# Another order in the prologue of a recurrence and expert kernel: whose statistics come first, which products stand in front

## The chip, the cores and the metric

The kernel runs on one core of one Trainium2 chip. A core has a matrix engine (TensorE, PE in the profile), a vector engine (VectorE, DVE), a scalar engine (ScalarE, ACT), a general one (GpSimd, POOL) and a sync engine (SP) that issues transfers. Each works through its own queue in order and waits on semaphores for the others. PE writes to PSUM, the small accumulation memory; the rest lives in SBUF. The metric is the device time of one execution in microseconds, as median of several.

## The reference, cut to what matters

x is 16 sequences of 128 tokens with 256 channels. A recurrence over time (with ctx as its values) is added to it, and then a routed feed-forward of 32 experts:

```
x = x + tanh(g_xattn) * wkv(time_decay, time_first, k=layernorm(x), v=ctx)
x = x + tanh(g_ffn) * experts(layernorm(x))

wkv, a step:  y = (e1*aa + e2*v) / (e1*bb + e2)      # e1, e2 exponentials
              aa, bb = e1b*aa + e2b*v, e1b*bb + e2b
experts:      logits = h @ gate_weight.T; probs = softmax(logits)
              combine = top 8 of 32, those under TAU dropped, normalised
              out += (silu(h @ Wg.T) * (h @ Wu.T)) @ Wd.T * combine[:, e]
```

## The kernel before

**Tiling.** Tokens go in pairs of sequences (256 tokens, pairs 0 to 7) through the recurrence and in groups of two pairs (512 tokens, 4 groups) through the experts. Inner channels of all 32 experts are cut into 24 slices of 128 (4 channels of each expert). A *unit* is one slice of one group: gate and up projection (`gate_up`), silu on ACT, product on DVE (`dve_prod`), multiplication by the routing weights (`dve_h`), a split into two halves, and the down projection (`down`). For full precision each operand is a sum of two f16 parts, high and low, and each product is three: high x high, high x low, low x high (`project`).

**The prologue.** Before group 0 can be projected, both of its pairs must go through the recurrence and two norms. Group 0's first eight units are therefore done in two halves: first on pair 0 alone (`half` 0, eight units of 2 x 6 products of 256 columns), later on pair 1 (`half` 1). The chain for one pair is: statistics of x (DVE, for pairs 2 and 3 ACT), reciprocal root on POOL (`pool_scale1`), norm (`act_norm1`), transposes on PE (`pe_keys`), exp (`act_exp`), values, scan, sums, reciprocals, mix and residual on DVE; transposes back (`pe_natural`), statistics (`dve_stats2`), root and shift on POOL (`pool_scale2`), norm (`act_norm2`), transposes (`pe_normalised`), the high part xn_hi (`act_x_high`) and the low part xn_lo (`dve_x_low`). Then the projection may start. The routing (`pe_logits`, `dve_route_logits`, `act_route_exp`, `dve_route_weights`, `dve_route_spread`) needs both pairs.

**Weights.** 24 slices come through a ring of four buffers `w_stage`. ACT makes the high part w_hi (`weight_high`), and for slices whose low part POOL makes (the table `POOL_LOWS`) it also scales the stage in place. The low part w_lo is made by POOL (`pool_weight_low`) or DVE (`dve_weight_low`), and the next slice of the ring may only be loaded after it (`load_weights`).

**What sets the order.** Nothing but the order in which each engine's block is written. Semaphores hold each step back until its inputs are there; a waiting instruction holds up all behind it on its engine. What holds the products on PE back: gate products of half-unit e wait for silu e-2 (`silu_ready`), up products for the product e-3 (`prod_ready`), as there are two and three PSUM buffers. In the loop over m, `pair_at(m, two, even, odd)` says at which m a step of pair 2, of a later even or of a later odd pair stands, and `routed_at` the same for a group's routing.

## Time and profile before

| | |
|---|---|
| time, median of 3 | 425.29 us (425.2 to 425.94) |
| the profiled execution | 425.95 us, its span 424.1 us |
| PE busy | 394.9 us, 93%, 2032 matmuls; granted clock 1.0 in the mean |
| DVE busy | 312.1 us, 74% |
| ACT busy | 206.7 us, 49% |
| POOL busy | 37.1 us, 9% |
| low part of a weight slice, on DVE (L589) | 951 ns each, 16 of them |
| the same on POOL (L446) | 1795 ns each, 8 of them |
| high part on ACT (L276), scaling of w_stage (L278) | 841 ns, 833 ns each |
| w_stage from issue to landing | 3.3 us |

Busy time is an average over stages with different limits: what bounds a stage is read from the waits in it. Times in the rows count from the span's start. The end of a matmul is modelled, some 0.16 us behind the start of the next one, so the distance from start to start gives its rate.

### The profile page before, as it was taken

What the parts mean: (1) busy time and instruction counts of PE and PEld (TensorE: products, weight loads), DVE (VectorE), ACT (ScalarE), POOL (GpSimd) and SP (SyncE); (2) the same over time, 40 slices, a digit from 0 to 9 for tenths busy, and PEclk for the clock granted to TensorE, in tenths of its full rate; (3) what the DMA queues carried; (4) which work ended last, traced back from release to release, by engine and by line L of the source; (5) the groups of instructions that cost most, each with busy time, mean ns of one, the idle gap of its engine ahead of it and who ended that gap; (6) DMA issues with size and microseconds to landing.
All of it is one profiled execution on the core that took longest, in us unless ns stands there. A gap on an engine that the chain in (4) does not pass through costs nothing.

```text
span 424.1 us, 5642 instructions
## 1 busy us (share of the span) xinstructions
PE 394.9 (93%) x2032; PEld 195.9 (46%) x2032; DVE 312.1 (74%) x566; ACT 206.7 (49%) x403; POOL 37.1 (9%) x60
## 2 busy tenths in 40 slices
PE   2059998998999999999999999999999999999996
PEld 1038853443445444444454444444444444444442
DVE  4998989999857897679566898779647554544555
ACT  5974777575657345435558245443254332233232
POOL 3450003023200000101100000100100000000000
PEclk9999999999999999999999999999999999999999
DMA  7813531236000010000000010000000010000001
GB/s 249 274 67 118 191 111 74 76 108 227 2 2 0 2 49 0 2 0 2 0 1 2 0 51 0 2 0 1 2 0 2 0 49 2 1 2 0 0 2 49
DMA packets 11452, 18.23 MB, mean 43 GB/s; under 512 B 1184, under 2 KB 7328, under 8 KB 11424
## 3 DMA queue, kind: packets, MB, share of 16 engines
q1 hardware_dynamic: 11136, 17.83, 12.5%
q8 instruction: 16, 0.26, 0.3%
q14 instruction: 12, 0.10, 0.1%
q10 hardware_dynamic: 288, 0.04, 0.1%
HBM read 15.77 MB, written 2.10 MB: 42 GB/s over the span
## 4 chain that ended last, share of the span: by engine, by line
PE 80%; DVE 12%; issue 3%; ACT 3%; DMA 1%; POOL 1%; DVEq 0%; POOLq 0%
PE ps_gate L789 26%; PE ps_acc L814 26%; PE ps_up L789 26%; DVE hidden L597 2%; DVE G L537 2%; DVE h_lo L451 2%; DVE G L526 2%; DVE w_lo L589 1%; DMA x_nat<-in_x 1%; DVE G L531 1%; PE ps_h L752 1%; PE ps_h L760 1%; ACT L347 1%; PE ps_h L770 1%; DVE st L494 1%
## 5 line engine op out<-in xcount | busy, mean ns | idle before, releaser
L347 ACT ACTIVATE hidden<-ps_gate 128x512 f32<-128x512 f32 (+1 forms) x104 | 58.5, 563 | 185.2 <-PE ps_gate L789 184.8
L597 DVE TENSOR_TENSOR hidden<-hidden,ps_up 128x512 f32<-128x512 f32 (+1 forms) x104 | 66.8, 645 | 96.7 <-PE ps_up L789 84.6
L789 PE MATMUL ps_gate<-xn_hi,w_hi 128*128 128x512 f16 (+1 forms) x208 | 75.9, 365 | 2.2 <-DVE xn_lo L550 1.6
L789 PE MATMUL ps_up<-xn_hi,w_hi 128*128 128x512 f16 (+1 forms) x208 | 76.0, 365 | 0.0
L789 PE MATMUL ps_up<-xn_lo,w_hi 128*128 128x512 f16 (+1 forms) x208 | 76.0, 365 | 0.0
L789 PE MATMUL ps_up<-xn_hi,w_lo 128*128 128x512 f16 (+1 forms) x208 | 76.0, 365 | 0.0
L789 PE MATMUL ps_gate<-xn_hi,w_lo 128*128 128x512 f16 (+1 forms) x208 | 76.0, 365 | 0.0
L789 PE MATMUL ps_gate<-xn_lo,w_hi 128*128 128x512 f16 (+1 forms) x208 | 76.0, 365 | 0.0
L814 PE MATMUL ps_acc<-h_hi,w_hi 128*128 128x512 f16 x192 | 72.8, 379 | 1.3 <-DVE h_lo L451 1.2
L814 PE MATMUL ps_acc<-h_lo,w_hi 128*128 128x512 f16 x192 | 72.8, 379 | 0.0
L814 PE MATMUL ps_acc<-h_hi,w_lo 128*128 128x512 f16 x192 | 72.8, 379 | 0.0
L451 DVE TENSOR_TENSOR h_lo<-hidden,h_hi 128x512 f16<-128x512 f32 x96 | 67.5, 703 | 0.1
L604 DVE TENSOR_TENSOR hidden<-hidden,comb 128x512 f32<-128x512 f32 x96 | 66.0, 687 | 1.2
L354 ACT CAST h_hi<-hidden 128x512 f16<-128x512 f32 x96 | 58.5, 610 | 6.3 <-DVE hidden L604 6.3
L814 PEld LDWEIGHTS ps_acc<-h_hi,w_hi 128*128 128x128 f16 x192 | 18.8, 98 | 25.4 <-DVE h_lo L451 3.5
L789 PEld LDWEIGHTS ps_up<-xn_lo,w_hi 128*128 128x128 f16 x208 | 20.5, 99 | 21.4
L789 PEld LDWEIGHTS ps_up<-xn_hi,w_lo 128*128 128x128 f16 x208 | 20.6, 99 | 21.4
L789 PEld LDWEIGHTS ps_up<-xn_hi,w_hi 128*128 128x128 f16 x208 | 20.5, 99 | 21.3
L789 PEld LDWEIGHTS ps_gate<-xn_hi,w_lo 128*128 128x128 f16 x208 | 20.5, 99 | 21.4
L789 PEld LDWEIGHTS ps_gate<-xn_hi,w_hi 128*128 128x128 f16 x208 | 20.5, 98 | 21.3 <-POOL w_lo L446 1.9
L814 PEld LDWEIGHTS ps_acc<-h_hi,w_lo 128*128 128x128 f16 x192 | 18.8, 98 | 22.7
L789 PEld LDWEIGHTS ps_gate<-xn_lo,w_hi 128*128 128x128 f16 x208 | 20.5, 99 | 18.8
(112 smaller groups left out, 353.1 us busy)
## 6 DMA issues: line engine op xcount, KB each, us to landing
w_stage<-in_weights SPq DMA_DIRECT2D x24, 384.0 KB, 3.3
x_nat<-in_x SPq DMA_DIRECT2D x8, 256.0 KB, 4.8
ctxT<-in_ctx SPq DMA_DIRECT2D x8, 256.0 KB, 4.9
xT<-in_xt SPq DMA_DIRECT2D x8, 256.0 KB, 5.4
out_y<-xT SPq DMA_DIRECT2D x8, 256.0 KB, 2.1
gate_w<-in_gate ACTq DMA_DIRECT2D x1, 32.0 KB, 2.8
par<-in_params ACTq DMA_DIRECT2D x1, 4.0 KB, 2.4
```

The lines of the kernel that those rows point to most:

```text
L347: nc.scalar.activation(hidden[:, n % HRING, columns(half)], ps_gate[:, e % 2, 0:width(half)], ACT.Silu, scale=GU_UNSCALE).then_inc(silu_re ...
L354: nc.scalar.copy(h_hi[:, n % SRING, :], hidden[:, n % HRING, :]).then_inc(hh_ready, 1)
L451: nc.vector.tensor_tensor(h_lo[:, n % SRING, :], hidden[:, n % HRING, :], h_hi[:, n % SRING, :], ALU.subtract).then_inc(hl_ready, 1)
L494: last = nc.vector.bn_stats(st_[:, i, :], src[:, i, :])
L526: ch.link(nc.vector.tensor_tensor_scan(flat(G[:, kh]), flat(lam[:, kh]), flat(F[:, p % 2, kh]), 0.0, ALU.mult, ALU.add))
L531: ch.link(nc.vector.scalar_tensor_tensor(now, now, c_in[:, kh:kh + 1], F[:, p % 2, kh, :, 1:], ALU.mult, ALU.add))
L537: ch.link(nc.vector.reciprocal(den, den))
L589: nc.vector.scalar_tensor_tensor(w_lo[:, j, :], w_stage[:, j % WRING, :], WSCALE, w_hi[:, j, :], ALU.mult, ALU.subtract).then_inc(wl_dve, 1)
L597: nc.vector.tensor_tensor(h, h, ps_up[:, e % 3, 0:width(half)], ALU.mult).then_inc(prod_ready, 1)
L604: nc.vector.tensor_tensor(h, h, comb[:, n // NJ % 2, :], ALU.mult).then_inc(h_ready, 1)
L789: last = nc.tensor.matmul(acc, w[:, j, col], xx[:, kh, tok], start=(kh == 0 and i == 0), stop=(kh == KH - 1 and i == 2))
L814: last = nc.tensor.matmul(ps_acc[:, m, :], w[:, j, col], h[:, n % SRING, :], start=(j == 0 and i == 0), stop=(j == NJ - 1 and i == 2), ski ...
```

## The change

Five things are reordered up to the eight half-units of pair 1, and nothing of what is computed changes.

- ACT takes exp of pair 0 ahead of norm one of pair 1 and of gate_hi, and norm one of pair 3 only at m = -4. Weight slices 4 to 7 are scaled in place too, since POOL makes their low parts; their places among the silus shift.
- DVE takes the statistics of pair 0 (`dve_stats2`) ahead of all work on pair 1, both scans of pair 1 behind them, xn_lo of pair 0 ahead of the sums of pair 1, and the products of units 0 and 1 among the reciprocals. It no longer makes low parts 4 to 7.
- For pair 0 POOL makes only the reciprocal root (`pool_first_scale2`), and DVE the shift nm2 (`dve_first_shift2`). Low part 2 on POOL starts with the residual of pair 0, low parts 3 to 5 with the first reciprocal of pair 1, 6 with its residual, 7 behind its scale.
- PE does the products with xn_hi of a pair's first unit in front (`first_high`) and those with xn_lo behind (`first_low`); for pair 1 the logits stand between. The transposes of pair 1 move from behind units 1 and 4 to behind units 5 and 6.
- In the loop norm two, xn_hi and xn_lo of pair 2 stand one m earlier, and POOL's waits on `sums_ready` are renumbered, since one reciprocal is no longer cut in two.

```diff
-POOL_LOWS = (0, 1, 2, 3, 11, 12, 18, 19)
+POOL_LOWS = (0, 1, 2, 3, 4, 5, 6, 7, 11, 12, 18, 19)
...
             act_norm1(act, 0)
+            act.wait_ge(u_ready, 2)
+            act_exp(act, 0)
             act_norm1(act, 1)
             nc.scalar.activation(gate_hi[:], gate_w[:], ACT.Copy, scale=WSCALE).then_inc(gates_ready, 1)
-            act.wait_ge(u_ready, 2)
-            act_exp(act, 0)
             act_exp(act, 1)
...
             act_norm1(act, 2)
-            act_norm1(act, 3)
             act_norm2(act, 0)
             act_exp(act, 2)
             act_x_high(act, 0)
             weight_high(act, 4)
+            act_silu(act, 0, 0)
             weight_high(act, 5)
-            act_silu(act, 0, 0)
+            act_silu(act, 1, 0)
+            act_silu(act, 2, 0)
             weight_high(act, 6)
-            act_silu(act, 1, 0)
+            act_silu(act, 3, 0)
             weight_high(act, 7)
...
+        def pool_first_scale2(pool):
+            pool.wait_ge(var2_ready, 1)
+            nc.gpsimd.tensor_tensor(rs2[:, 0], ve2[:, 0], halfpow[:].unsqueeze(2), ALU.pow).then_inc(rs2_ready, 1)
...
             pool_scale1(pool, ch, 2)
+            pool.wait_ge(x2_ready, 1)
+            pool_weight_low(pool, 2)
+            pool_first_scale2(pool)
             pool_scale1(pool, ch, 3)
-            pool_scale2(pool, ch, 0)
             pool.wait_ge(sums_ready, 3)
-            pool_weight_low(pool, 2)
             pool_weight_low(pool, 3)
+            pool_weight_low(pool, 4)
+            pool_weight_low(pool, 5)
+            pool.wait_ge(x2_ready, 2)
+            pool_weight_low(pool, 6)
             pool_scale2(pool, ch, 1)
+            pool_weight_low(pool, 7)
...
+        def dve_first_shift2(dve):
+            dve.wait_ge(rs2_ready, 1)
+            nc.vector.tensor_tensor(nm2[:, 0], less2[:, 0], rs2[:, 0], ALU.mult).then_inc(nm2_ready, 1)
...
             dve_residual(dve, 0)
+            dve_stats2(dve, ch, 0)
             dve_values(dve, ch, 1, 0)
+            dve_values(dve, ch, 1, 1)
+            dve_first_shift2(dve)
             dve_scan(dve, ch, 1, 0)
-            dve_stats2(dve, ch, 0)
-            dve_values(dve, ch, 1, 1)
             dve_scan(dve, ch, 1, 1)
+            dve_x_low(dve, 0)
             dve_sums(dve, ch, 1, 0)
             dve_sums(dve, ch, 1, 1)
-            dve_inverse(dve, ch, 0, slice(0, 1))
-            dve_x_low(dve, 0)
-            dve_inverse(dve, ch, 0, slice(1, PAIR))
+            dve_inverse(dve, ch, 0)
+            dve_prod(dve, 0, 0)
             dve_inverse(dve, ch, 1)
+            dve_prod(dve, 1, 0)
             dve_mix(dve, ch, 0)
             dve_mix(dve, ch, 1)
             dve_residual(dve, 1)
-            dve_prod(dve, 0, 0)
-            dve_weight_low(dve, 4)
+            dve_prod(dve, 2, 0)
             dve_stats2(dve, ch, 1)
...
+        def project_high(half, gu, acc):
+            tok = columns(half)
+            for kh in range(KH):
+                col = slice((kh * 2 + gu) * P, (kh * 2 + gu + 1) * P)
+                nc.tensor.matmul(acc, w_hi[:, 0, col], xn_hi[:, kh, tok], start=(kh == 0), stop=False)
+                nc.tensor.matmul(acc, w_lo[:, 0, col], xn_hi[:, kh, tok], start=False, stop=False)
...
+        def first_high(pe, half):
+            e = projection(0, half)
+            wait_low(pe, 0)
+            pe.wait_ge(xh_ready, half + 1)
+            if half:
+                pe.wait_ge(silu_ready, e - 1)
+            project_high(half, 0, ps_gate[:, e % 2, 0:PTOK])
+            if half:
+                pe.wait_ge(prod_ready, e - 2)
+            project_high(half, 1, ps_up[:, e % 3, 0:PTOK])
+
+        def first_low(pe, half):
+            e = projection(0, half)
+            pe.wait_ge(xl_ready, half + 1)
+            project_low(half, 0, ps_gate[:, e % 2, 0:PTOK]).then_inc(gate_done, 1)
+            project_low(half, 1, ps_up[:, e % 3, 0:PTOK]).then_inc(up_done, 1)
...
-            for n in range(OPEN):
+            first_high(pe, 0)
+            first_low(pe, 0)
+            for n in range(1, OPEN):
                 gate_up(pe, n, 0)
-                if n == 1:
+                if n == 5:
                     pe_natural(pe, 1)
-                if n == 4:
+                if n == 6:
                     pe_normalised(pe, 1)
-                if n == 6:
-                    pe.wait_ge(gate_split, 1)
-                    pe_logits(pe, 0)
-                    pe_logits(pe, 1)
+            first_high(pe, 1)
+            pe.wait_ge(gate_split, 1)
+            pe_logits(pe, 0)
+            pe_logits(pe, 1)
+            first_low(pe, 1)
```

How the instructions stand on ACT at the start of the program, before (xn1 is the result of norm one, F that of exp, of pair 0 from ps_up and of pair 1 from ps_acc):

```order
L305 ACTIVATE xn1<-x_nat,nm1,rs1 128x256 [waits nm1_ready]
L305 ACTIVATE xn1<-x_nat,nm1,rs1 128x256
L305 ACTIVATE xn1<-x_nat,nm1,rs1 128x256 [waits nm1_ready]
L305 ACTIVATE xn1<-x_nat,nm1,rs1 128x256
L372 ACTIVATE gate_hi<-gate_w 128x64
L315 ACTIVATE F<-ps_up,u_low 128x2x128 [waits kT_ready,u_ready]
L315 ACTIVATE F<-ps_up,u_low 128x2x128
L315 ACTIVATE F<-ps_acc,u_low 128x2x128 [waits kT_ready]
L315 ACTIVATE F<-ps_acc,u_low 128x2x128
```

The same place in the changed kernel:

```order
L306 ACTIVATE xn1<-x_nat,nm1,rs1 128x256 [waits nm1_ready]
L306 ACTIVATE xn1<-x_nat,nm1,rs1 128x256
L316 ACTIVATE F<-ps_up,u_low 128x2x128 [waits kT_ready,u_ready]
L316 ACTIVATE F<-ps_up,u_low 128x2x128
L306 ACTIVATE xn1<-x_nat,nm1,rs1 128x256 [waits nm1_ready]
L306 ACTIVATE xn1<-x_nat,nm1,rs1 128x256
L375 ACTIVATE gate_hi<-gate_w 128x64
L316 ACTIVATE F<-ps_acc,u_low 128x2x128 [waits kT_ready]
L316 ACTIVATE F<-ps_acc,u_low 128x2x128
```

gate_hi, which VectorE's split gate_lo waits for by `gates_ready`, moved from the fifth to the seventh row, behind an exp that waits for PE.

VectorE from the residual of pair 0 (xT) to the second scan of pair 1, before (st2, mv2, less2 and ve2 are the statistics, G the scan):

```order
L546 TENSOR_TENSOR xT<-G,xT 128x2x256 [waits xt_loaded0,dve_step]
L517 TENSOR_TENSOR F<-F,ctxT 128x2x128 [waits F_ready,ctx_loaded1]
L526 SCALAR_TENSOR_TENSOR G<-lam,F 128x516 [waits x2_ready,dve_step]
L494 BN_STATS st2<-ps_up 128x6 [waits nat_ready,dve_step]
L494 BN_STATS st2<-ps_up 128x6
L497 BN_AGGR mv2<-st2 128x2 [waits dve_step]
L497 BN_AGGR mv2<-st2 128x2
L509 TENSOR_SCALAR less2<-mv2 128x2 [waits dve_step]
L510 TENSOR_SCALAR ve2<-mv2 128x2
L517 TENSOR_TENSOR F<-F,ctxT 128x2x128 [waits F_ready,ctx_loaded1]
L526 SCALAR_TENSOR_TENSOR G<-lam,F 128x516 [waits dve_step]
```

In the changed kernel:

```order
L563 TENSOR_TENSOR xT<-G,xT 128x2x256 [waits xt_loaded0,dve_step]
L507 BN_STATS st2<-ps_up 128x6 [waits nat_ready]
L507 BN_STATS st2<-ps_up 128x6
L510 BN_AGGR mv2<-st2 128x2 [waits dve_step]
L510 BN_AGGR mv2<-st2 128x2
L522 TENSOR_SCALAR less2<-mv2 128x2 [waits dve_step]
L523 TENSOR_SCALAR ve2<-mv2 128x2
L530 TENSOR_TENSOR F<-F,ctxT 128x2x128 [waits F_ready,ctx_loaded1]
L530 TENSOR_TENSOR F<-F,ctxT 128x2x128 [waits F_ready,ctx_loaded1,dve_step]
L549 TENSOR_TENSOR nm2<-less2,rs2 128x2 [waits rs2_ready,dve_step]
L539 SCALAR_TENSOR_TENSOR G<-lam,F 128x516 [waits x2_ready]
L539 SCALAR_TENSOR_TENSOR G<-lam,F 128x516 [waits dve_step]
```

The statistics moved ahead of values and scan, and directly behind the residual, whose transposes on PE they wait for (`nat_ready`); a wait for POOL's root (`rs2_ready`) is new.

VectorE from the reciprocals of pair 1 on, before:

```order
L537 RECIPROCAL G<-G 128x128
L537 RECIPROCAL G<-G 128x2x128 [waits dve_step]
L541 SCALAR_TENSOR_TENSOR G<-G,tg 128x2x128 [waits dve_step] x2
L546 TENSOR_TENSOR xT<-G,xT 128x2x256 [waits xt_loaded1,dve_step]
L597 TENSOR_TENSOR hidden<-hidden,ps_up 128x256 [waits up_done,silu_ready]
L589 SCALAR_TENSOR_TENSOR w_lo<-w_stage,w_hi 128x768 [waits wh_ready]
L494 BN_STATS st2<-ps_h 128x6 [waits nat_ready]
```

In the changed kernel:

```order
L554 RECIPROCAL G<-G 128x2x128 [waits dve_step]
L614 TENSOR_TENSOR hidden<-hidden,ps_up 128x256 [waits up_done,silu_ready,dve_step]
L554 RECIPROCAL G<-G 128x2x128
L614 TENSOR_TENSOR hidden<-hidden,ps_up 128x256 [waits up_done,silu_ready,dve_step]
L558 SCALAR_TENSOR_TENSOR G<-G,tg 128x2x128
L558 SCALAR_TENSOR_TENSOR G<-G,tg 128x2x128 [waits dve_step]
L563 TENSOR_TENSOR xT<-G,xT 128x2x256 [waits xt_loaded1,dve_step]
L614 TENSOR_TENSOR hidden<-hidden,ps_up 128x256 [waits up_done,silu_ready]
L507 BN_STATS st2<-ps_h 128x6 [waits nat_ready]
```

Two products moved in front of the residual of pair 1 and among its reciprocals, and the third now stands between that residual and the statistics.

## Rows read from the trace of the kernel before

**Rows 1.** Windows: stretch, its length, busy us of PE, PEld, DVE, ACT, POOL, granted clock, DMA.
```profile
46.40:424.10 377.70, 372.06 (x1860) 177.78 (x1860) 273.84 (x481) 173.53 (x333) 20.83 (x31) 1.00 0.07 26
```

**Rows 2.** Timeline 6 to 10 us: start, duration, engine, line, tiles, [idle before <-releaser].
```profile
6.59 2.27 ACT L305 ACTIVATE xn<-x_nat,nm,rs 128x256 f32<-128x256 f32 x4
...
8.77 0.24 ACT L372 ACTIVATE gate_hi<-gate_w 128x64 f16<-128x64 f32 x1
...
9.00 0.84 ACT L315 ACTIVATE F<-ps_up,u_low 128x256 f32<-128x256 f32 x2
9.04 0.23 DVE L636 SCALAR_TENSOR_TENSOR gate_lo<-gate_w,gate_hi 128x64 f16<-128x64 f32 x1 [0.80 <-ACT gate_hi L372]
...
9.58 0.43 DVE L517 TENSOR_TENSOR F<-F,ctxT 128x256 f32<-128x256 f32 x1 [0.31 <-ACT F L315]
```

**Rows 3.** Timeline 19 to 29 us, from the residual of pair zero to the first projection.
```profile
19.05 0.42 POOL L432 TENSOR_SCALAR ve<-dev 128x2 f32<-128x2 f32 x1 [1.10 <-ACTq L290]
...
19.45 0.69 DVE L546 TENSOR_TENSOR xT<-G,xT 128x512 f32<-128x512 f32 x1
...
20.06 0.42 DVE L517 TENSOR_TENSOR F<-F,ctxT 128x256 f32<-128x256 f32 x1
...
20.20 1.12 PE L752 MATMUL ps_up<-ident,xT 128*128 128x128 f32 x4 [10.16 <-DVE xT L546]
...
21.78 0.76 DVE L494 BATCH_NORM_STATS2 st<-ps_up 128x6 f32<-128x256 f32 x2
...
23.18 0.79 POOL L433 TENSOR_TENSOR rs<-ve,halfpow 128x2 f32<-128x2 f32 x1
...
24.71 1.02 ACT L324 ACTIVATE xn<-ps_up,nm,rs 128x256 f32<-128x256 f32 x2 [0.51 <-POOL nm L434]
...
26.94 0.58 ACT L330 CAST xn_hi<-ps_up 128x512 f16<-128x512 f32 x1 [0.47 <-PE ps_up L760]
...
28.46 0.37 PE L789 MATMUL ps_gate<-xn_hi,w_hi 128*128 128x256 f16 x1 [1.56 <-DVE xn_lo L550]
```

**Rows 4.** Timeline, low weight parts on POOL and what DVE does beside them.
```profile
14.71 3.23 POOL L446 TENSOR_TENSOR w_lo<-w_stage,w_hi 128x768 f16<-128x768 f32 x2 [6.98 <-DVEq L536]
14.72 3.65 DVE L537 RECIPROCAL G<-G 128x256 f32<-128x256 f32 x2
...
90.81 1.54 DVE L451 TENSOR_TENSOR h_lo<-hidden,h_hi 128x512 f16<-128x512 f32 x1
```

**Rows 5.** Chain that ended last, 27 to 50 us: start, us, engine, tile, line, count.
```profile
31.18 1.28 PE ps_gate L789 x6
...
34.88 0.66 PE ps_up L789 x6
...
41.21 0.59 PE ps_h L770 x24
```

**Rows 6.** Timeline 32 to 37 us, pair one.
```profile
32.15 0.69 DVE L546 TENSOR_TENSOR xT<-G,xT 128x512 f32<-128x512 f32 x1
...
33.54 0.69 PE L752 MATMUL ps_h<-ident,xT 128*128 128x128 f32 x4
...
34.26 0.76 DVE L494 BATCH_NORM_STATS2 st<-ps_h 128x6 f32<-128x256 f32 x2 [0.21 <-PE ps_h L752]
...
35.48 0.74 DVE L597 TENSOR_TENSOR hidden<-hidden,ps_up 128x256 f32<-128x256 f32 x2
...
36.65 1.02 ACT L324 ACTIVATE xn<-ps_h,nm,rs 128x256 f32<-128x256 f32 x2
```

**Rows 7.** Timeline 41 to 48 us, the routing.
```profile
41.84 0.29 DVE L558 TENSOR_REDUCE top<-ps_h 128x4 f32<-128x128 f32 x1
...
44.20 0.31 ACT L334 ACTIVATE E<-lg 128x128 f32<-128x128 f32 x1
...
46.35 0.27 PE L789 MATMUL ps_gate<-xn_hi,w_hi 128*128 128x256 f16 x1 [0.61 <-ACT hidden L347]
...
47.19 0.75 DVE L597 TENSOR_TENSOR hidden<-hidden,ps_up 128x256 f32<-128x256 f32 x2
```

More of the change, by code:

```diff
@@ L385, in _ @@
             weight_high(act, 4)
+            act_silu(act, 0, 0)
             weight_high(act, 5)
-            act_silu(act, 0, 0)
+            act_silu(act, 1, 0)
+            act_silu(act, 2, 0)
             weight_high(act, 6)
-            act_silu(act, 1, 0)
+            act_silu(act, 3, 0)
             weight_high(act, 7)
-            act_silu(act, 2, 0)
-            act_silu(act, 3, 0)
+            act_silu(act, 4, 0)
+            act_silu(act, 5, 0)
             act_norm2(act, 1)
-            act_silu(act, 4, 0)
+            act_silu(act, 6, 0)
             act_x_high(act, 1)
-            act_silu(act, 5, 0)
-            act_silu(act, 6, 0)
             act_silu(act, 7, 0)
@@ L408, in _ @@
                     weight_high(act, OPEN + 6 + m)
+                if m == -4:
+                    act_norm1(act, 3)
                 if (g := routed_at(m, 3)) is not None:
@@ L414, in _ @@
                     act_high(act, n)
-                if (p := pair_at(m, 16, 13, 21)) is not None:
+                if (p := pair_at(m, 15, 13, 21)) is not None:
                     act_norm2(act, p)
-                if (p := pair_at(m, 17, 14, 22)) is not None:
+                if (p := pair_at(m, 16, 14, 22)) is not None:
                     act_x_high(act, p)
@@ L683, in _ @@
                     dve_route_logits(dve, ch, g)
-                if (p := pair_at(m, 18, 15, 23)) is not None:
+                if (p := pair_at(m, 17, 15, 23)) is not None:
                     dve_x_low(dve, p)
@@ L791, in project, with project_low @@
             return last
+        def project_high(half, gu, acc):
[4 more added lines that the diff above has]
+                nc.tensor.matmul(acc, w_lo[:, 0, col], xn_hi[:, kh, tok], start=False, stop=False)
+        def project_low(half, gu, acc):
+            tok = columns(half)
+            for kh in range(KH):
+                col = slice((kh * 2 + gu) * P, (kh * 2 + gu + 1) * P)
+                last = nc.tensor.matmul(acc, w_hi[:, 0, col], xn_lo[:, kh, tok], start=False, stop=(kh == KH - 1))
+            return last
+        def first_high(pe, half):
[13 more added lines that the diff above has]
+            project_low(half, 1, ps_up[:, e % 3, 0:PTOK]).then_inc(up_done, 1)
         def gate_up(pe, n, half):
@@ L796, in gate_up @@
                 wait_low(pe, n)
-            if n % NJ == 0:
-                pe.wait_ge(xl_ready, 1 if half == 0 else PAIR * (n // NJ + 1))
+            if n and n % NJ == 0:
+                pe.wait_ge(xl_ready, PAIR * (n // NJ + 1))
             if e >= 2:
@@ L850, in _ @@
                     pe_natural(pe, p)
-                if (p := pair_at(m, 17, 14, 22)) is not None:
+                if (p := pair_at(m, 16, 14, 22)) is not None:
                     pe_normalised(pe, p)
-                if (unit := projected_at(m)) is not None:
+                if m > -OPEN and (unit := projected_at(m)) is not None:
                     gate_up(pe, *unit)
```

16 lines of the change are left out of this document (6 added, 10 removed).

## The prediction

> **What bounds the kernel now.** I read the page first: TensorE (PE) is busy 93% of the span, as the table above has it. Then the view by windows: from 46.40 us to the end PE is busy 372.06 of 377.70 us [rows 1], so behind the prologue at most 5.6 us are not matmul time, and part of that is the last write. The end is therefore the start of the first projection, plus the products, plus the gaps on PE. A change of the prologue can move the start, the rate of the first products, and the gaps up to about 52 us. So I read the timeline engine by engine up to there. The reader is to see three things in it: where VectorE (DVE) starts pair zero [rows 2], how the first projection comes to start at 28.46 [rows 3], and how far behind one another the small results of pair one and of the routing lie [rows 6, 7]. The profiled execution took 425.95 us (span 424.1 and 1.85 around it), the median is 425.29; I sum on the profiled one and subtract 0.66 at the end.
>
> **Step 1, the copy gate_hi on ScalarE (ACT).** DVE splits the gate weights (gate_lo) before it touches pair zero, and the split waits for gate_hi. Now gate_hi starts at 8.77, the split at 9.04, and neither costs anything, since F of pair zero is only there for DVE at 9.58 [rows 2]. In the new order ACT does exp of pair zero first (9.00, waiting for PE's transposes as now; both halves take 0.84, so the next operation starts about 0.75 later), then norm one of pair one, then gate_hi. Four norms take 2.27, so two take 1.13: 9.75 + 1.13 = 10.88; gate_hi 0.24, gate_lo 0.23: DVE starts pair zero at 11.35 and not 9.58. That is 1.75 late. Queued behind the waiting split is all of DVE's pair zero, with PE and POOL after it. ACT itself is about 2 us late from there, since exp of pair one waits for transposes of a later xn1; its statistics of pairs two and three end near 23.4, still ahead of what it does next.
>
> **Step 2, statistics of pair zero.** The residual starts at 19.45 + 1.75 = 21.20, PE's transposes 0.75 behind it (20.20 against 19.45) and take 1.12: 21.95 to 23.07. Today DVE is in the values and the scan of pair one until 21.78, when it takes the statistics [rows 3]; in the new order it stands idle and takes them at 23.10. So the edit wins 0.4 of the 1.75, and DVE has lost 1.3 more of its own time. The last of the statistics, ve, is there 1.32 later, 24.42. POOL has by then had scale one of pair two (today it begins at 19.05, now with ACT about 21.1) and low part 2, 1.62 (two take 3.23 [rows 4]), ending about 24.3: just in time. The power takes 0.79, the product on DVE some 0.2: norm two of pair zero starts at 25.5, against 24.71. Everything from there to xn_hi keeps its distance (26.94 - 24.71 = 2.23, and 0.58 long): xn_hi is there at 28.35. Today PE waits in addition for xn_lo, 1.56 of idle before 28.46 [rows 3]; now the first eight products need xn_hi alone, and xn_lo (0.69) is ready long before they have run for 1.7. First product at 28.5, that is, no gain and no loss (bounds 28.2 to 28.9).
>
> **Step 3, the residual of pair one.** From statistics to this residual DVE needs 32.15 - 21.78 = 10.37 today. Added are: the values and the scan that stood ahead (21.78 - 20.06 = 1.72), the wait for the power and its product 0.3, 0.2 more idle before xn_lo (DVE is through with both scans at about 27.95), two products of unit 0 and 1 at 0.35 each (0.7), less 0.15 for a reciprocal that is no longer cut in two. And low parts 3, 4 and 5 now start on POOL with the first reciprocal and take 3 x 1.62 = 4.86, while DVE's two reciprocals (3.65 [rows 4]) and two products take 4.35: the mix that follows reads SBUF twice and meets the third low part. The trace has this case: h_lo at 90.81 took 1.54 beside a low part on POOL, where the residual, of the same size and form, takes 0.69 [rows 3, 4]. I take 0.5. Sum 13.6: the residual runs from 36.7 to 37.4, against 32.15. The Trainium skill, "SBUF — State Buffer", section "Who interferes with whom", says the same in general: an operation of VectorE with two SBUF inputs and one of GpSimd that reads SBUF do not overlap, and the later one waits for the whole of the other. By that rule the 0.5 is due; without it the residual would be 0.5 sooner, and as the next step shows, PE would not notice.
>
> **Step 4, PE through units 0 to 6.** Products of 256 columns go at 1.28 us for six up to 33.5 and at 0.66 for six afterwards [rows 5]: 213 ns is the rate of 1.2 GHz, 109 ns that of 2.4 GHz, while the granted clock reads 1.00 in both. I keep 24 products at the slow rate: 28.5 + 5.1 = 33.6; units 2 to 5 at 1.31 each: 38.85. There stand the transposes of pair one (the residual has been ready since 37.4). Today they start at 33.54, DVE's statistics 0.72 later, and the next product of a unit 1.22 behind the start of these [rows 6]. Now: statistics 39.6, product 40.8 to 41.2. But unit 6's second half may not start before that product (prod_ready of unit 3), and PE is there at 38.85 + 0.44 + 0.66 = 39.95: **a gap of 1.3**. Next on PE are the transposes of the normalised pair one. ACT's norm starts 36.65 - 34.26 = 2.39 after the statistics and takes 1.02 [rows 6]: 43.0. PE is there at 41.9: **1.1**. Unit 7 needs low part 7, which POOL makes only behind this pair's scale, 41.95 + 1.62 = 43.6: **0.1**.
>
> **Step 5, the routing.** Unit 7 (1.31) and eight high products (0.87) bring PE to 45.75, the logits (0.59 [rows 5]) and their drain to 46.5; DVE takes the maximum at 46.55, against 41.84. Exp follows about 0.65 later, 47.2 (an estimate from two operations of 0.29; its table is loaded by then, while today it was the table that held it until 44.20). From exp to the first product behind the second table load it is 46.35 - 44.20 = 2.15 [rows 7]: 49.35. PE is there at 48.1: **1.25**, where today it is 0.61 by the row, 0.77 counted from issue as here. DVE reaches the product of the pair's unit 0 another 5.35 after the maximum (47.19 - 41.84): 51.9, done 52.3. PE wants it at 49.35 + 1.31 + 0.66 = 51.3: **1.0**.
>
> **Sum.** 0.05 + 1.3 + 1.1 + 0.1 + 1.25 - 0.77 + 1.0 = 4.0, and 0.2 for waits under 0.1 of this kind that follow (the transposes of the routing weights, first h_lo). 425.95 + 4.2 = 430.15, less 0.66: **429.5 us**. Can the loop give it back? Its gaps are 5.6 us with the tail [rows 1], and they are waits for work that starts from the same late point; I count nothing.
>
> **Cost at nothing.** Four scalings of w_stage on ACT (0.83 each in the table): ACT waits for PE between two silus, in the new order too. Norm one of pair three goes behind m = -4: its transposes come only in the loop. Four low parts off DVE: they filled idle time there. The ring's weights arrive later, as low part 3 does; with the 3.3 to landing of the table weight 7 is there near 36, when ACT comes to it. If this cover fails, silus of units 4 and 5 slip by up to 1.
>
> **Rivals.**
> A, **faster clock**: the gap before the first product shrinks from 1.56 to about 0.6, and the slow rate may count from the transposes, ending up to 2 us sooner. Then PE meets the residual of pair one (37.4) instead of its own queue: the transposes at 37.45 and not 38.85, all behind them 1.4 sooner: 428.1. For it speaks the short gap, against it that today's five slow microseconds began with the products. The Trainium skill, "TensorE: Matmul & The Clock Gate", section "What's actually happening", has the activity monitor free-running, so that the switch need not keep its distance from the first product.
> B, **clock lost**: the gaps of 1.0 to 1.3 between 40 and 52 bring back the slow rate. 24 products at 104 ns more: 2.5, so 432.0. Against it: the gap at 46.35 left no trace in the rate behind it.
> C, **faster than before**: the loop is limited by DVE more than by PE, and DVE without four low parts (0.95 each in the table, 3.8) enters it ahead. Then up to 0.77 and some 2 us of the loop's gaps fall away: 422.5. It decides at one point: the product at 47.19 must come no later than now. Against it is Step 5, which puts it 4.7 later.
> D, **no change**: gate_hi does not hold DVE, or all waits meet cover: 425.3. The rows leave no such cover for DVE.
>
> **Chances.** Forecast 0.70 (its own range 428.4 to 431.0), A 0.12, B 0.07, C 0.07, D 0.04. A measurement of this kernel tells 0.2% (0.85 us) from nothing: faster 0.07, same 0.04, slower 0.89. The range 427.0 to 431.6 leaves out C, D and most of B.
>
> **What would show it.** DVE's first values start at 11.3 and not 9.6; statistics of pair zero stand behind an idle of 1.2; first product within 0.4 of 28.5; the residual of pair one near 36.7; gaps on PE of about 1 us before unit 6's up, the second transposes, and units 2 and 3 of the second half. I am wrong if PE runs without gaps from 28.5 to 52, or if the first product comes before 27.5.

## The result, and the profile after

The changed kernel takes 429.68 us in the median of four executions (429.34, 429.44, 429.92, 431.66), the kernel before 425.38 (four as well, 425.20 to 425.94). The ratio is 1.0108 with a 95% interval of 1.0076 to 1.0141. The prediction was 429.5, slower.

| profile | before | after |
|---|---|---|
| profiled execution, its span | 425.95, 424.1 us | 429.34, 427.5 us |
| PE busy | 394.9 us, 93% | 395.0 us, 92% |
| DVE busy | 312.1 us, 74% | 309.0 us, 72% |
| ACT busy | 206.7 us | 208.9 us |
| POOL busy | 37.1 us | 42.8 us |

PE is busy for as long in both in total, so the 3.4 us between the profiled executions are, on balance, idle time of PE. The question is where it idles. I go through the places in the order of the prediction's steps. In all timelines the columns are start, duration, engine, line, operation and tiles, and in brackets the idle time before with what ended it.

**ScalarE's first block and pair zero.** The timeline of after, 8 to 12 us, ACT and DVE:

```profile
8.97 0.84 ACT L316 ACTIVATE F<-ps_up,u_low 128x256 f32<-128x256 f32 x2 [1.33 <-PE ps_up L753]
...
10.68 0.25 ACT L375 ACTIVATE gate_hi<-gate_w 128x64 f16<-128x64 f32 x1
10.96 0.23 DVE L653 SCALAR_TENSOR_TENSOR gate_lo<-gate_w,gate_hi 128x64 f16<-128x64 f32 x1 [2.75 <-ACT gate_hi L375]
11.11 0.42 DVE L530 TENSOR_TENSOR F<-F,ctxT 128x256 f32<-128x256 f32 x1
```

DVE stands 2.75 us before gate_lo, where it stood 0.80 [rows 2]. Its first values come 1.53 later than before. From there to the first projection, all engines:

```profile
20.97 0.69 DVE L563 TENSOR_TENSOR xT<-G,xT 128x512 f32<-128x512 f32 x1
20.98 0.73 POOL L434 TENSOR_SCALAR ve<-dev 128x2 f32<-128x2 f32 x1 [1.51 <-ACTq L291]
...
22.71 1.64 POOL L453 TENSOR_TENSOR w_lo<-w_stage,w_hi 128x768 f16<-128x768 f32 x1
22.87 0.76 DVE L507 BATCH_NORM_STATS2 st<-ps_up 128x6 f32<-128x256 f32 x2 [1.21 <-PE ps_up L765]
...
24.53 0.80 POOL L441 TENSOR_TENSOR rs<-ve,halfpow 128x2 f32<-128x2 f32 x1 [0.17 <-DVE ve L523]
...
25.65 1.02 ACT L325 ACTIVATE xn<-ps_up,nm,rs 128x256 f32<-128x256 f32 x2 [1.14 <-DVE nm L549]
...
28.60 0.37 PE L811 MATMUL ps_gate<-xn_hi,w_hi 128*128 128x256 f16 x1 [0.77 <-ACT xn_hi L331]
```

The statistics start behind 1.21 us of idle, the root on POOL follows low part 2, and the first product comes at 28.60 against 28.46 [rows 3]. It waits for xn_hi now (0.77) and not for xn_lo (1.56).

**Pair one on DVE.** Mixes and residual, with the low parts that POOL makes beside them:

```profile
30.83 4.86 POOL L453 TENSOR_TENSOR w_lo<-w_stage,w_hi 128x768 f16<-128x768 f32 x3 [2.82 <-DVEq L553]
...
35.08 1.40 DVE L558 SCALAR_TENSOR_TENSOR G<-G,tg 128x256 f32<-128x256 f32 x2
36.52 0.69 DVE L563 TENSOR_TENSOR xT<-G,xT 128x512 f32<-128x512 f32 x1
...
38.90 0.76 DVE L507 BATCH_NORM_STATS2 st<-ps_h 128x6 f32<-128x256 f32 x2 [1.36 <-PE ps_h L765]
```

The residual starts 4.4 us later than at 32.15 [rows 6] and ends at 37.21. It has then been ready for 1.06 when PE comes to its transposes (38.27, shown below): DVE stands idle for 1.36 before the statistics.

**PE from the first products to the routing.** The rows of after in which PE's rate changes, the transposes of pair one (38.27), and every row in which PE idled:

```profile
31.11 0.41 PE L802 MATMUL ps_gate<-xn_hi,w_hi 128*128 128x256 f16 x1
31.32 0.30 PE L802 MATMUL ps_gate<-xn_lo,w_hi 128*128 128x256 f16 x1
31.46 0.27 PE L802 MATMUL ps_gate<-xn_hi,w_lo 128*128 128x256 f16 x1
...
37.60 0.28 PE L802 MATMUL ps_up<-xn_hi,w_hi 128*128 128x256 f16 x1 [0.30 <-DVE hidden L614]
...
38.27 0.60 PE L765 MATMUL ps_h<-ident,xT 128*128 128x128 f32 x4
...
40.60 0.28 PE L802 MATMUL ps_up<-xn_hi,w_hi 128*128 128x256 f16 x1 [0.78 <-DVE hidden L614]
...
42.38 0.66 PE L773 MATMUL ps_h<-ident,xn 128*128 128x128 f32 x4 [0.95 <-ACT xn L325]
...
48.70 0.27 PE L802 MATMUL ps_gate<-xn_hi,w_hi 128*128 128x256 f16 x1 [1.08 <-ACT hidden L348]
...
51.73 0.28 PE L802 MATMUL ps_up<-xn_hi,w_hi 128*128 128x256 f16 x1 [0.90 <-DVE hidden L614]
```

The distance between starts falls from 0.21 to 0.11 at 31.46, after about 13 slow products; in the profiled execution of before there were 24, until 33.5 [rows 5]. Behind it stand five gaps where before had one (46.35 [rows 7]). The starts of the same PE instruction in both traces show how the lateness grows and shrinks:

| place on PE | before | after | late by |
|---|---|---|---|
| first product | 28.46 | 28.60 | 0.14 |
| unit 2 of the second half | 46.35 | 48.70 | 2.35 |
| first down product | 65.11 | 69.14 | 4.03 |
| transposes of the residual of pair 3 | 104.20 | 107.58 | 3.38 |
| end of the span | 424.1 | 427.5 | 3.4 |

So from the first product to unit 2 the new kernel needs 2.21 us more, from there to the first down product 1.68 more, from there to the transposes of pair 3 0.65 less, and behind them as long as before.

The transposes of pair 3 are a place that the prediction did not look at. First before, then after, DVE and PE only:

```profile
102.21 0.69 DVE L546 TENSOR_TENSOR xT<-G,xT 128x512 f32<-128x512 f32 x1
103.42 0.69 DVE L550 TENSOR_TENSOR xn_lo<-ps_h,xn_hi 128x512 f16<-128x512 f32 x1
104.20 0.63 PE L752 MATMUL ps_h<-ident,xT 128*128 128x128 f32 x4 [1.13 <-issue]
```

```profile
104.01 0.68 DVE L567 TENSOR_TENSOR xn_lo<-ps_h,xn_hi 128x512 f16<-128x512 f32 x1
106.84 0.69 DVE L563 TENSOR_TENSOR xT<-G,xT 128x512 f32<-128x512 f32 x1
107.58 0.66 PE L765 MATMUL ps_h<-ident,xT 128*128 128x128 f32 x4 [0.17 <-DVE xT L563]
```

In before the residual is ready at 102.9, yet PE starts at 104.20, just as xn_lo of pair 2 ends (104.11). Both use the tile ps_h: `pe_natural` waits for `xl_ready`, so that the transposes don't overwrite it before xn_lo has read it. The profile puts the 1.13 down to "issue", not to DVE. In after, xn_lo of pair 2 stands one m earlier and ahead of the residual, and the wait is 0.17.

### The profile page after: what moved, and what is told of

It reads as the page before. It is cut to its first block, busy times and chain, and to the rows that moved or that the text cites. A ratio compares the mean times of both kernels' runs of the same rounds, so it can differ in the third digit from the quotient of the medians.

```text
span 427.5 us, 5645 instructions
## 1 busy us (share of the span) xinstructions
PE 395.0 (92%) x2032; PEld 194.6 (46%) x2032; DVE 309.0 (72%) x562; ACT 208.9 (49%) x407; POOL 42.8 (10%) x63
## 4 chain that ended last, share of the span: by engine, by line
PE 77%; DVE 13%; ACT 4%; issue 3%; DMA 1%; POOL 0%; DVEq 0%; ACTq 0%
PE ps_acc L859 25%; PE ps_up L802 24%; PE ps_gate L802 24%; DVE G L554 3%; DVE hidden L614 2%; DVE h_lo L458 2%; DVE w_lo L606 1%; DVE G L558 1%; ACT L348 1%; DVE G L539 1%; DMA x_nat<-in_x 1%; DVE st L507 1%; DVE G L544 1%; PE ps_h L765 1%; PE ps_h L773 1%
## 5 line engine op out<-in xcount | busy, mean ns | idle before, releaser
L802 PE MATMUL ps_up<-xn_hi,w_hi 128*128 128x512 f16 (+1 forms) x204 | 74.4, 365 | 2.0 <-DVE hidden L614 2.0
L802 PE MATMUL ps_gate<-xn_hi,w_hi 128*128 128x512 f16 (+1 forms) x204 | 74.5, 365 | 1.2 <-ACT hidden L348 1.1
L802 PE MATMUL ps_gate<-xn_lo,w_hi 128*128 128x512 f16 (+1 forms) x204 | 74.4, 365 | 0.0
L802 PE MATMUL ps_up<-xn_lo,w_hi 128*128 128x512 f16 (+1 forms) x204 | 74.3, 364 | 0.0
L802 PE MATMUL ps_up<-xn_hi,w_lo 128*128 128x512 f16 (+1 forms) x204 | 74.3, 364 | 0.0
L802 PE MATMUL ps_gate<-xn_hi,w_lo 128*128 128x512 f16 (+1 forms) x204 | 74.3, 364 | 0.0
L859 PEld LDWEIGHTS ps_acc<-h_lo,w_hi 128*128 128x128 f16 x192 | 18.8, 98 | 21.8
```

What stands on the lines that cost most here:

```text
L802: last = nc.tensor.matmul(acc, w[:, j, col], xx[:, kh, tok], start=(kh == 0 and i == 0), stop=(kh == KH - 1 and i == 2))
L859: last = nc.tensor.matmul(ps_acc[:, m, :], w[:, j, col], h[:, n % SRING, :], start=(j == 0 and i == 0), stop=(j == NJ - 1 and i == 2), ski ...
```

## The experiments

Medians are of five or more executions unless said otherwise, and "before" ran beside each group of them, at 425.54 to 425.71. The ratios are to that. After did not run again beside them, so a difference to its 429.68 carries what chips differ by, up to 0.3 us in the medians of before. Four groups of questions follow: where ScalarE's order acts, what the loop's shift gives, what PE's place for the transposes and POOL's low parts do, and what a better kernel keeps.

**ScalarE's first block, undone in after.**

```diff
-            act.wait_ge(u_ready, 2)
-            act_exp(act, 0)
             act_norm1(act, 1)
             nc.scalar.activation(gate_hi[:], ...)
+            act.wait_ge(u_ready, 2)
+            act_exp(act, 0)
```

> The changed kernel with ScalarE's first block in the old order (norm one of pairs 0 and 1, gate_hi, then exp of pair 0). Theory T1, the place of gate_hi carries 1.5 to 1.8 us of the loss through the whole program: VectorE's first values at 9.6 instead of 11.11, first product near 27.0 instead of 28.60, residual of pair one near 35.0, and the time 1.8 below the changed kernel, 427.9 us, still 2.5 above the kernel before. Rival T2, the loss is made between VectorE and PE behind the first product (late transposes of pair one) and an earlier start only lengthens the gaps there: under 0.5 gained, 429.3. Rival T3, clock: the slow rate of the first products ends at a fixed time and not with a number of products, so the earlier start brings more slow products (18 to 20 instead of 13) and 0.6 of the 1.8 is lost: 428.5.

Measured: 428.01 us, ratio to before 1.0052 (1.0038 to 1.0065). The first values start at 9.56, the residual of pair one at 34.71, the first product at 26.79. So 1.7 us are won, as T1 said. Norm two of pair zero starts at 23.83, where after has 25.65.

**The same order put into the kernel before.**

> The kernel before with only ScalarE's first block in the new order (exp of pair 0 ahead of norm one of pair 1 and of gate_hi). T1: VectorE's first values near 11.1 instead of 9.58, all behind 1.5 to 1.8 later, first product near 30.1, 427.1 us against 425.4. T2 (the lateness is absorbed by the waits behind): 425.4 to 425.8. T3, the slow rate ends at a fixed time near 31.5 to 33.5: the first product at 30.1 then sees fewer slow products and only about 1.0 is lost: 426.4.

Measured: 427.01 us, 1.0037 (1.0024 to 1.0049), 1.4 above before. The first product is at 29.93. T1 expected 1.7 and T3 1.0. The profiled execution had as many slow products as that of before (24), until 35.0 and not 33.5, so T3's idea that the slow rate ends at a fixed time is not borne out here.

**Only VectorE's wait for gate_hi taken away in after.** This asks whether the prediction named the right carrier.

```diff
-            dve.wait_ge(gates_ready, 1)
-            nc.vector.scalar_tensor_tensor(gate_lo[:], ...).then_inc(gate_split, 1)
...
             dve_residual(dve, 0)
+            dve.wait_ge(gates_ready, 1)
+            nc.vector.scalar_tensor_tensor(gate_lo[:], ...).then_inc(gate_split, 1)
```

> The changed kernel with only the split gate_lo on VectorE moved behind the residual of pair 0, so that VectorE no longer waits for gate_hi and starts its values at 9.6. Theory T1, as the prediction had it (VectorE's wait for gate_hi is what makes pair zero late): first product 1.5 sooner, near 27.0, and 428.0 us as in the run with ScalarE's old order. Rival T1b, two carriers of the same lateness: ScalarE itself is 1.7 late (exp of pair 1 at 11.99, statistics of pair 2 behind it), POOL's scale one of pair 2 waits for these and stands ahead of low part 2 and of the root of pair 0, so norm two of pair 0 still starts near 25.6 whatever VectorE does: the residual comes at 19.2, first product stays at 28.6, time 429.7, no gain.

Measured: 429.69 us, 1.0097 (1.0079 to 1.0115), six executions: 428.68, 428.79, 428.87, and 430.52, 430.73, 430.98. The upper three have a lower mean granted clock, of which more below. Against the three executions of after without it (429.34 to 429.92) the lower three are 0.65 faster from median to median, and the first product is 0.62 earlier (27.98). The timeline, DVE, POOL and ACT:

```profile
19.35 0.69 DVE L563 TENSOR_TENSOR xT<-G,xT 128x512 f32<-128x512 f32 x1
20.91 0.19 POOL L434 TENSOR_SCALAR ve<-dev 128x2 f32<-128x2 f32 x1 [3.06 <-ACTq L291]
...
21.25 0.76 DVE L507 BATCH_NORM_STATS2 st<-ps_up 128x6 f32<-128x256 f32 x2 [1.07 <-PE ps_up L765]
...
22.10 1.64 POOL L453 TENSOR_TENSOR w_lo<-w_stage,w_hi 128x768 f16<-128x768 f32 x1
...
22.33 1.43 DVE L522 TENSOR_SCALAR less<-mv 128x2 f32<-128x2 f32 x1
23.68 0.15 DVE L523 TENSOR_SCALAR ve<-mv 128x2 f32<-128x2 f32 x1
...
23.91 0.80 POOL L441 TENSOR_TENSOR rs<-ve,halfpow 128x2 f32<-128x2 f32 x1 [0.17 <-DVE ve L523]
...
25.03 1.02 ACT L325 ACTIVATE xn<-ps_up,nm,rs 128x256 f32<-128x256 f32 x2 [0.59 <-DVE nm L549]
```

The residual and the statistics of pair zero are 1.6 earlier than in after, but norm two is only 0.62 earlier. POOL has waited 3.06 for ScalarE's statistics of pair 2, then makes its scale and low part 2, and only then the root of pair zero. POOL's own order lets the root start no sooner than 23.74, when low part 2 ends. The input of the root is no sooner there either: DVE's tiny `less`, 0.17 long in the kernel with ScalarE's old order, takes 1.43 beside low part 2 and ends with it (23.76), so ve is done at 23.83. In after the same operation took 0.43, from 23.95, and also ended just behind low part 2. So ScalarE's lateness travels two ways, one over DVE's values and one over ACT's statistics and POOL's queue. With the first taken out, the second alone keeps norm two at 25.03, 1.2 of the 1.8 behind 23.83. How much the first alone would carry was not run in this kernel. T1 as the prediction told it falls, and T1b holds except for the 0.6.

**The loop's shift, undone in after and put alone into before.**

```diff
-                if (p := pair_at(m, 17, 15, 23)) is not None:
+                if (p := pair_at(m, 18, 15, 23)) is not None:
                     dve_x_low(dve, p)
```

(and the same by one for norm two and xn_hi on ACT and for the transposes on PE)

> The changed kernel with norm two, xn_hi and xn_lo of pair 2 at their old place in the loop (one m later). If this shift is what gave back 1.0 us before the transposes of pair three (natural of pair 3 at 107.58 with 0.17 of wait, 104.20 with 1.13 before), the gap comes back and the time is 1.0 higher, 430.7. Rival: the reprieve at that place comes from the products' lateness against pair three's residual, which POOL's renumbered waits or the late pair set; then the time does not change, 429.7.

> The kernel before with only the loop's shift (norm two, xn_hi and xn_lo of pair 2 one m earlier). If the shift removes the wait of 1.13 at 104.20: 424.4 us, 1.0 below the kernel before, and xn_lo of pair 2 some 2.5 us ahead of its old 103.42. Rival: no change, 425.4, the wait stays or moves to the next unit.

Measured: undone in after 431.54 us, four executions, 1.0137 (1.0121 to 1.0153); 430.58 and 431.07 without the lower clock, 1.4 above the median of after's three such executions. The shift alone in before: 424.89 us, 0.9982 (0.9973 to 0.9991), 0.75 below, over ten executions; an eleventh lasted 1315.67 us, for a reason that was not looked into. The same place as above, in before with the shift:

```profile
99.19 0.68 DVE L550 TENSOR_TENSOR xn_lo<-ps_h,xn_hi 128x512 f16<-128x512 f32 x1
...
102.02 0.69 DVE L546 TENSOR_TENSOR xT<-G,xT 128x512 f32<-128x512 f32 x1
102.77 0.44 PE L752 MATMUL ps_h<-ident,xT 128*128 128x128 f32 x2 [0.17 <-DVE xT L546]
```

xn_lo is 4.2 earlier, the transposes follow the residual at once. This part of the change is a gain of its own, and the traces give its size free of what the prologue did: from the first down product to the transposes of pair 3 the distance is 39.09 to 39.10 us in the four kernels with the old loop (before, before with ScalarE's new order, before with low parts 4 to 7 on POOL, after with the old loop) and 38.43 to 38.45 in the eight with the new one. So the shift is worth 0.65 in either kernel. Of the 1.4 in after about half is something else: the profiled execution with the old loop had some 23 slow products at its start against 13, and the medians are of two executions and three.

**The clock in the middle of the prologue.** The profiled execution of after with the old loop was one of the slower ones. Its windows (length, busy time and count of PE, PEld, DVE, ACT, POOL, then the granted clock, DMA share and GB/s), 40 to 50 us, and its two gaps on PE:

```profile
40.00:42.00 2.00, 0.83 (x6) 0.51 (x6) 1.51 (x8) 0.33 (x1) 1.25 (x3) 1.00 0.53 167
42.00:44.00 2.00, 1.26 (x9) 0.98 (x10) 0.00 (x0) 1.53 (x4) 1.23 (x1) 0.88 0.00 0
44.00:46.00 2.00, 2.00 (x11) 1.40 (x10) 1.02 (x2) 1.41 (x3) 0.00 (x0) 0.50 0.89 269
46.00:48.00 2.00, 2.00 (x35) 1.62 (x34) 0.06 (x1) 0.29 (x1) 0.00 (x0) 0.77 0.95 275
```

```profile
40.97 0.28 PE L802 MATMUL ps_up<-xn_hi,w_hi 128*128 128x256 f16 x1 [1.08 <-DVE hidden L614]
42.74 0.66 PE L773 MATMUL ps_h<-ident,xn 128*128 128x128 f32 x4 [0.94 <-ACT xn L325]
```

The granted clock is 0.50, the 1.2 GHz level, in the stretch from 44 to 46, with parts of its neighbours; in the timeline 16 products of 256 columns, from 43.5 to 46.7, stand 0.21 apart and not 0.11: 1.7 us. Ahead of it PE had two gaps of about 1.1 us with 0.7 us of work between them. The profiled executions with ScalarE's old order and with gate_lo late show the same: 14 and 15 slow products behind the same two gaps. The profiled execution of after has the two gaps in the same places (40.60 and 42.38), the first somewhat shorter, and kept 1.00 throughout. So this is rival B of the prediction, and it comes in some executions only. The mean clock of each execution tells which had one, not where. The gaps in the table are of the profiled execution and counted from start to start, less the time of the product between, some 0.16 more than the bracket in a row:

| kernel | gaps on PE between 34 and 46 us, us | executions with a mean clock of 0.996 or less |
|---|---|---|
| before and all four variants of it | none above 0.92 | 0 of 89 |
| after | 0.46, 0.94, 1.11 | 1 of 4 |
| after, ScalarE's old order | 1.05, 1.11 | 1 of 5 |
| after, old loop | 1.24, 1.10 | 2 of 4 |
| after, gate_lo late | 1.12, 1.11 | 3 of 6 |
| after, transposes behind unit 4 | 0.49, 1.05 | 0 of 5 |
| both repairs | 0.32, 1.05 | 0 of 10 |
| after, low parts 4 to 7 on DVE | 2.62, 3.10 | 5 of 5 |

One such execution costs 1.2 to 2.2 us over the others of its kernel. Gaps of 1.24 and 1.07 stand at 48.70 and 51.73 in after as well, and no profiled execution shows a fall there; between them PE works for 2 us.

**The transposes of pair one behind unit 4 and not 5, in after.**

```diff
-                if n == 5:
+                if n == 4:
                     pe_natural(pe, 1)
```

> The changed kernel with the transposes of pair 1's residual behind unit 4 instead of unit 5. T1 (PE's place for the transposes makes statistics, root and norm two of pair 1 late, and the gaps of 0.94 and 1.11 behind them): PE waits for the residual there (it is ready at 37.2, PE is there near 37.0, so at most 0.5 of new gap), all of pair 1 comes 1.0 to 1.3 sooner, time 428.5. Rival T2 (the residual of pair 1 is the bound and not PE's queue): the new gap eats what is won, 429.5. T4, clock: shorter gaps behind one another make executions with a returned slow rate rarer; if gaps of 1 us remain, one execution in four still shows a mean clock of 0.995 and 2 us more.

Measured: 428.59 us, 1.0069 (1.0057 to 1.0081). The timeline of PE, and of DVE beside it:

```profile
37.10 0.66 PE L765 MATMUL ps_h<-ident,xT 128*128 128x128 f32 x4 [0.33 <-DVE xT L563]
41.27 0.65 PE L773 MATMUL ps_h<-ident,xn 128*128 128x128 f32 x4 [0.89 <-ACT xn L325]
```

```profile
36.35 0.69 DVE L563 TENSOR_TENSOR xT<-G,xT 128x512 f32<-128x512 f32 x1
37.80 0.76 DVE L507 BATCH_NORM_STATS2 st<-ps_h 128x6 f32<-128x256 f32 x2 [0.42 <-PE ps_h L765]
```

PE now waits a little for the residual, the gap before unit 6's second half is gone, and 1.1 us are won. T1 holds: in after PE's own order made pair one late, by its place for the transposes. The second gap, before the transposes of the normalised pair (1.11 in after), stays at 1.05.

**Both repairs together, in after** (ScalarE's old order, transposes behind unit 4).

> The changed kernel with both repairs: ScalarE's first block in the old order, and the transposes of pair 1 behind unit 4. If the two losses add (1.5 to 1.8 and 1.1 of them found apart), 426.8; still 1.2 above the kernel before. If they overlap, since an earlier PE meets the residual of pair 1 sooner: 427.5. With one gap of 1 us left near 39 and none close behind it, no execution shows a returned slow rate (mean clock 0.999 to 1.0 in all).

Measured: 426.72 us over ten executions (426.58 to 427.23), 1.0025 (1.0016 to 1.0034). The two losses add: 1.7 and 1.1 make 2.8, and 429.68 less 426.72 is 2.96. What is left, 1.0 above before although the loop's shift gives 0.65, sits mostly behind the routing: from unit 2 of the second half to the first down product it is 20.44 to 20.45 us in after and in all six variants of it, and 18.76 to 18.77 in before and its four. None of the edits touched that stretch, so which part of the change makes these 1.68 (the logits moved on PE, or DVE's order) is not shown.

**Low parts 4 to 7, back on VectorE in after.** The four stand where DVE has the residual of pair one behind it: 4 and 5 ahead of its statistics, 6 and 7 ahead of xn_lo.

> The changed kernel with the low parts of weight slices 4 to 7 back on VectorE (no scaling on ScalarE for them, none of them on POOL). T1 (VectorE is what pair 1 waits for, and these four moves are the part of the change that wins): four times 0.95 between the residual of pair 1 and xn_lo put products and xn_lo later, 2.0 to 2.5 slower, 432.0. Rival T5 (low parts 3 to 5 on POOL hold up VectorE's mixes and the residual, and POOL's low parts 6 and 7 are late): the residual comes 0.4 to 0.5 sooner, near 36.0, and the time is 0.5 below the changed kernel, 429.2.

Measured: 435.61 us, 1.0231 (1.0212 to 1.0251), slower by 3.6 than T1 expected. PE:

```profile
37.92 0.28 PE L801 MATMUL ps_gate<-xn_hi,w_hi 128*128 128x256 f16 x1 [2.46 <-DVE w_lo L601]
45.75 0.40 PE L801 MATMUL ps_gate<-xn_hi,w_hi 128*128 128x256 f16 x1 [2.93 <-DVE w_lo L601]
```

What costs is not DVE's busy time but that a unit waits for its own low part: the residual is late in the new order, and low parts 4 and 6 come only behind it and behind the late statistics. The mean clock is 0.996 or less in all five executions; in the profiled one the clock fell behind each of the two gaps, and some 27 products of 256 columns ran at the slow rate, 2.8 us by 0.104 each. Without those it would be near 432.7, an estimate. T5 was right in its own small part: without low parts 4 and 5 on POOL beside them the two mixes take 1.00 and not 1.40, and the residual starts at 35.97 and not 36.52.

**Low parts 4 to 7 on POOL, alone in before.**

```diff
-POOL_LOWS = (0, 1, 2, 3, 11, 12, 18, 19)
+POOL_LOWS = (0, 1, 2, 3, 4, 5, 6, 7, 11, 12, 18, 19)
...
             pool_weight_low(pool, 3)
+            pool_weight_low(pool, 4)
+            pool_weight_low(pool, 5)
             pool_scale2(pool, ch, 1)
+            pool_weight_low(pool, 6)
+            pool_weight_low(pool, 7)
```

> The kernel before with one part of the change alone: low parts 4 to 7 on POOL (4 and 5 ahead of the scale of pair 1, 6 and 7 behind it), four moves of 0.95 off VectorE, four scalings on ScalarE added. Rival C's premise (VectorE relieved of 3.8 us enters the routing and the loop ahead): the gaps of 0.77 at 46.35 and 0.96 at 65.11 shrink, 424.0. T1 (in the old order these moves fill idle time of VectorE, and a mix beside low part 4 or 5 is held up as long as POOL reads): second mix 1.8 instead of 0.5, residual of pair 1 up to 1.1 later, time 425.6 to 426.4.

Measured: 426.44 us over eleven executions, 1.0015 (1.0006 to 1.0024). POOL, DVE and PE:

```profile
26.31 6.69 POOL L446 TENSOR_TENSOR w_lo<-w_stage,w_hi 128x768 f16<-128x768 f32 x4 [1.72 <-DVEq L540]
```

```profile
31.02 2.27 DVE L545 SCALAR_TENSOR_TENSOR G<-G,tg 128x256 f32<-128x256 f32 x2
33.32 0.69 DVE L550 TENSOR_TENSOR xT<-G,xT 128x512 f32<-128x512 f32 x1
```

```profile
34.07 0.66 PE L752 MATMUL ps_h<-ident,xT 128*128 128x128 f32 x4 [0.76 <-DVE xT L550]
```

The two mixes take 2.27 us where they took 1.01; the second ends at 33.29, just behind the end of POOL's row (26.31 + 6.69 = 33.00). The residual is 1.17 later than at 32.15 [rows 6], and PE waits 0.76 for it. The gaps of 0.77 and 0.96 behind the routing did not shrink. So DVE's low parts did fill idle time, and the premise of rival C is wrong. The Trainium skill, "SBUF — State Buffer", section "Who interferes with whom", has a DVE instruction with two SBUF inputs contend with a GpSimd instruction that reads SBUF, the later one blocked for the whole of the other. The trace agrees: 1.26 us longer, until POOL's fourth low part was done.

**A version faster than both kernels:** before, with the loop's shift and the products with xn_hi in front for pair 0 alone.

```diff
+            first_high(pe, 0)
+            first_low(pe, 0)
-            for n in range(OPEN):
+            for n in range(1, OPEN):
```

> The kernel before with two parts of the change alone: for pair 0 the products with xn_hi of the first unit in front (no wait for xn_lo), and the loop's shift. T1: first product at 27.8 instead of 28.46, 0.6 sooner; with the loop's 0.75 together 424.1 us, faster than both kernels. Rival T2: an earlier first product lands in front of the same late pair 1 and the 0.6 turns into a gap before its transposes (ready at 32.9) or is lost as slow products: 424.8, as with the loop's shift alone.

Measured: 424.76 us over eleven executions (424.63 to 424.99), 0.9980 (0.9971 to 0.9988). The two rows of PE that matter, and the residual between them on DVE:

```profile
27.60 0.37 PE L797 MATMUL ps_gate<-xn_hi,w_hi 128*128 128x256 f16 x1 [0.77 <-ACT xn_hi L330]
...
32.84 0.80 PE L752 MATMUL ps_h<-ident,xT 128*128 128x128 f32 x4
```

```profile
32.09 0.69 DVE L546 TENSOR_TENSOR xT<-G,xT 128x512 f32<-128x512 f32 x1
```

The first product is 0.6 earlier than in the kernel with the shift alone (28.18), and the time is not: the shift alone gave 424.89, so all of the gain can be the shift's. PE's transposes start 0.06 behind the end of the residual of pair one (32.84 and 32.78), and so they do with the shift alone (32.62 and 32.56), where 16 products ran slow and here 22. T2 holds for this part: the bound there is DVE's pair one. In this execution the earlier start went into the six more slow products, 0.6 us; without them PE would have had to wait for the residual.

## Why the prediction came out as it did, step by step

**Step 1** was right in what it saw: gate_hi at 10.68 (forecast 10.88), the split at 10.96, DVE's first values 1.53 late (1.75). It was wrong on the mechanism. It held DVE's wait for gate_hi to be what counts and ACT's lateness to be covered. Taking the wait alone away gave 0.65, giving ACT its old order 1.7. The price of the step stands; its carrier is the whole block of ACT, with POOL's queue as the second way.

**Step 2**: statistics at 22.87 (23.10), norm two at 25.65 (25.5), first product at 28.60 (28.5). Right, and "no gain" with it. The step even named POOL "just in time", which was the second carrier; it wasn't followed up.

**Step 3**: residual at 36.52 (36.7). The mixes were held up by 0.4 (0.5), and two experiments show POOL's low parts as the cause: 1.00 with low parts 4 and 5 off POOL, 2.27 with four of them in a row on it.

**Step 4** missed one term. It kept 24 slow products; the profiled execution of after had about 13, which is 1.1 us sooner by 0.104 each. This was rival A's mechanism. Part of it was eaten at once by a gap at 37.60 that the step didn't have (0.46 from start to start), since PE came sooner to a product that stands behind the residual. The other gaps were 0.94 (1.3), 1.11 (1.1) and none (0.1). That the transposes' place behind unit 5 makes the first of them is shown by moving the transposes, which gave back 1.1 us; the second hardly changed (1.05).

**Step 5**: 1.24 (1.25) before unit 2 and 1.06 (1.0) before unit 3's second half. Behind it the first down product waits 1.30 and not 0.80; the step had 0.2 for all such waits and it was 0.5. This stretch is 1.68 longer than before where the steps said 1.2.

**What was not priced.** The prediction counted nothing for the loop ("I count nothing"), and the change list had an edit there. The shift of norm two, xn_hi and xn_lo of pair 2 is worth 0.65 us in the traces of either kernel, 0.75 in the medians of before. The wait that it removes stood in the trace of before as 1.13 us of idle "by issue" at 104.20, at the one place where both the edit and a gap are. This is the plainest miss.

**How the sum still met the median.** From profiled to profiled execution the change is 3.4, where the steps said 4.2: up to unit 2 the steps had 0.7 too much (above all the early rise of the rate), up to the first down product 0.5 too little, and in the loop 0.65 too much. Median to median it is 4.3. The difference of 0.9 lies in the executions: that of before which was profiled was the slowest of its four (24 slow products), that of after the fastest of its four (13). Were the early rise a matter of the execution alone, the medians would not have it; the slow products of the other executions can't be counted, so this is argued and not shown. The one execution of after with the fallen clock moves the median of four by 0.24 at most (429.44 without it). The loop's gain, which wasn't priced, was thus made up by waits sized too small and by the choice of executions. That the time came out within 0.2 us is in part luck.

**The rivals.** A's mechanism, slow products that end sooner, is real, but much of it is of the execution and not of the kernel: the profiled executions of before and its variants show 16 to 24 slow products, those of after and its variants 13 to 23. Whether the shorter gap before the first product makes them fewer on average, these twelve can't tell. B is real in 7 of 19 executions of after and its three variants with two neighbouring gaps. It was priced at 2.5 and costs 1.2 to 2.2. Its argument against ("the gap at 46.35 left no trace") looked at one lone gap of 0.8, not at two of 1.1 with little work between. C and D fell.

## What to carry to other kernels

When an instruction is moved on one engine, follow the lateness out on every engine that this one feeds: here the visible wait (2.75 us on DVE) was worth only 0.65 us, because a second chain over ACT and POOL was nearly as late. Price every edit, the small ones in a loop too, by laying it beside the gaps of the trace; a gap "by issue" before a write to PSUM asks who still reads that tile. And where PE gets two gaps of a microsecond close together, look at single executions and their granted clock, not at the median alone.
